# Weight magnitudes later in the queue, pattern scaling on VectorE, first row maxima in two bank pairs, and a new order of FC2

### What is the reference?

```python
xn = layernorm(x)
summary[c] = sum of xn over the 64 tokens that end at token 64*c, / 64   # c = 0 is token 0 alone
q = xn @ Wq + bq ; k = summary @ Wk + bk ; v = summary @ Wv + bv         # 16 heads of 64
attn = softmax(q k^T / 8, over chunks with 64*c <= position)
x = x + (attn v) @ Wo + bo

def block_quant(v):             # blocks of 32 along K
    e = floor(log2(max(amax(|block|), 2**-126)))
    return round(block / 2**(e-3)) * 2**(e-3)

def linear(x, w, b): return block_quant(x) @ block_quant(w).T + b
x = x + linear(gelu(linear(layernorm(x), w_fc, b_fc)), w_proj, b_proj)   # 1024 -> 4096 -> 1024
```

### Which lines change?

- The magnitudes of job n+1 are queued two steps later, inside the rounding of job n-1.
- The patterns are scaled on VectorE instead of GpSimd.
- The other tokens get a fifth buffer, in the place of `w_fc` job 7, which now waits for the end of the stream; the job list is reordered, and each of the last two steps of the stream advances the background by two steps instead of four.
- The selectors are loaded ahead of Wo, the maxima of slot 0 stand ahead of V and alternate between `psO`/`psT` and `psY`; the two attention output buffers change places.
- `wpT` chunks 8 to 11 are loaded ahead of the FFN; four chunks of FC2(0) stand ahead of FC1(1), four behind it.
- The last FC2 goes one accumulator at a time, into `psV`, `psS`, `psO`, `psT`, with the residual add and store of each behind it, and four output buffers for the last two groups.

```diff
@@ -215,7 +215,7 @@
     wfcT = at("wfcT", [128, NE, KT, 128], BF16, R1)
     lnb = [at(f"lnb{i}", [128, D], BF16, R1 + 32768 + 2048 * i) for i in range(3)]
     pats = at("pats", [128, 70, 32], BF16, R1 + 38912)
-    xs = [at(f"xs{i}", [128, 2, D], BF16, R1 + 43520 + 4096 * i) for i in range(4)]
+    xs = [at(f"xs{i}", [128, 2, D], BF16, R1 + (43520 + 4096 * i if i < 4 else 28672)) for i in range(5)]
 
 
     qT = at("qT", [128, NPAIR, TOK], BF16, R2)
@@ -258,7 +258,8 @@
     xam = at("xam", [128, 32], F32, R3 + 36864)
     xt = at("xt", [128, D], F32, R3 + 45312)
     xqTs = [at(f"xqT{i}", [128, KT, 256], BF16, o) for i, o in enumerate((R3 + 49408, R3 + 61696))]
-    ob = [at(f"ob{i}", [128, 512], F32, R3 + 69888 + 2048 * i) for i in range(2)]
+    ob = [at(f"ob{i}", [128, 512], F32, o) for i, o in
+          enumerate((R3 + 69888, R3 + 71936, R3, R3 + 2048))]
     hacc = at("hacc", [128, 256], F32, R3 + 77056)
     hpart = [at("hpart0", [128, 256], F32, R3 + 78080), at("hpart1", [128, 256], F32, R3 + 73984)]
     hM = at("hM", [128, 256], BF16, R3 + 79616)
@@ -296,8 +297,8 @@
         psY = psum("psY", 1024)
         psV = psum("psV", 512)
         psS = psum("psS", 512)
-        psO = psum("psO", 512)
-        psT = psum("psT", 512)
+        psOT = psum("psOT", 1024)
+        psO, psT = psOT[:, 0:512], psOT[:, 512:1024]
 
         def half_view(ps):
             return ps.bitcast(BF16).rearrange("p (j c) -> p j c", c=128)
@@ -350,12 +351,12 @@
         jobs = []
         for i in range(4):
             jobs += [("fc", i), ("pj", 2 * i), ("pj", 2 * i + 1)]
-        for i in range(4, 8):
+        for i in range(4, 7):
             jobs += [("fc", i), ("pj", 4 + i)]
-        for i in range(8, 16):
+        for i in range(7, 16):
             jobs.append(("fc", i))
             if i % 2:
-                jobs.append(("pj", 8 + i // 2))
+                jobs.append(("pj", 11 + (i - 7) // 2))
         job = {}
         n_pj = {"i": 0}
         n_fc = {"i": 0}
@@ -379,7 +380,7 @@
             hi = wst[k].bitcast(BF16)[:, 1::2]
             if kind == "fc":
                 u = wfcT[:, 2 * i:2 * i + 2].rearrange("p t j c -> p (t j c)")
-                free = st["stream_end"] if i >= 8 else []
+                free = st["stream_end"] if i >= 7 else []
             else:
                 b = n_pj["i"] % 2
                 n_pj["i"] += 1
@@ -423,7 +424,7 @@
                                         after=[t, gat_free[g]])
             yield
 
-        def weight_round(n):
+        def weight_round(n, then=None):
             kind, i = jobs[n]
             u = job[n, "u"]
             t = job[n, "max"]
@@ -456,6 +457,8 @@
             if n + 3 < len(jobs):
                 load_job(n + 3)
             yield
+            if then is not None:
+                then()
             t = op("vector", lambda E: E.tensor_tensor(out=u4, in0=u4, in1=mb, op=ALU.subtract), after=[t])
             trm_free[n % 2] = t
             job[n, "end"] = t
@@ -470,7 +473,7 @@
 
         def eligible(n):
             kind, i = jobs[n]
-            return kind == "pj" or i < 8 or bool(st["stream_end"])
+            return kind == "pj" or i < 7 or bool(st["stream_end"])
 
         def weights():
 
@@ -485,10 +488,15 @@
                         yield
                     weight_abs(n)
                 yield from weight_max(n)
-                if n + 1 < len(jobs) and eligible(n + 1):
-                    weight_abs(n + 1)
+                def ahead(n=n):
+                    if n + 1 < len(jobs) and eligible(n + 1):
+                        weight_abs(n + 1)
                 if due is not None:
-                    yield from weight_round(due)
+                    yield from weight_round(due, ahead)
+                else:
+                    ahead()
                 due = n
             yield from weight_round(due)
 
@@ -512,11 +520,11 @@
             k = t % 4
             xr_tok[t] = dma("gpsimd", f"xr{k}", xr[k], xown[128 * t:128 * t + 128, :], after=xr_free[k])
 
-        xs_free = [None] * 4
+        xs_free = [None] * 5
         xs_tok = {}
 
         def load_other(i):
-            k = i % 4
+            k = i % 5
             xs_tok[i] = dma("gpsimd", f"xs{k}", xs[k],
                             xoth[256 * i:256 * i + 256, :].rearrange("(t p) f -> p t f", p=128),
                             after=[xs_free[k]])
@@ -532,6 +540,7 @@
         load_own(3)
         load_job(1)
         load_other(3)
+        load_other(4)
         load_job(2)
 
         S_started = {}
@@ -569,7 +578,7 @@
         q_todo = []
 
         def other_stats(k):
-            b, kk = k % 4, k % 2
+            b, kk = k % 5, k % 2
             for c in range(2):
                 tv = op("vector", lambda E, c=c: E.bn_stats(
                     out=bnh[:, 6 * c:6 * c + 6], in_=xs[b][:, 0, 512 * c:512 * c + 512]),
@@ -636,11 +645,11 @@
             kk = k % 2
             for u in range(2):
                 t = 16 + 2 * k + u
-                tp = op("gpsimd", lambda E, u=u, t=t: E.tensor_scalar(
+                tp = op("vector", lambda E, u=u, t=t: E.tensor_scalar(
                     out=psc[kk][:, u, :], in0=pats[:, t, :], scalar1=rsa[kk][:, 1, u:u + 1], scalar2=None,
                     op0=ALU.mult), after=[rs_tok[k], t_pat, psc_free[kk]])
             if t in cross:
-                tp = op("gpsimd", lambda E: E.tensor_scalar(
+                tp = op("vector", lambda E: E.tensor_scalar(
                     out=psc[kk][:, 2, :], in0=pats[:, 64 + cross.index(t), :], scalar1=rsa[kk][:, 1, 1:2],
                     scalar2=None, op0=ALU.mult), after=[])
             psc_tok[k] = tp
@@ -650,11 +659,11 @@
             kk = k % 2
             s = tile_slot(16 + 2 * k)
             for u in range(2):
-                t = summary_mm(psc[kk][:, u, :], xs[k % 4][:, u, :], s, [psc_tok[k], xs_tok[k]])
+                t = summary_mm(psc[kk][:, u, :], xs[k % 5][:, u, :], s, [psc_tok[k], xs_tok[k]])
             if 16 + 2 * k + 1 in cross:
-                t = summary_mm(psc[kk][:, 2, :], xs[k % 4][:, 1, :], s + 1, [])
+                t = summary_mm(psc[kk][:, 2, :], xs[k % 5][:, 1, :], s + 1, [])
             psc_free[kk] = t
-            xs_free[k % 4] = t
+            xs_free[k % 5] = t
 
         def own_apply(k):
             kk = k % 2
@@ -712,7 +721,7 @@
 
         pend = None
         t_wv = None
-        pace = [(1, 1, 1) if k < 16 else (1, 1, 2) if k < NSTEP else (0, 0, 0) for k in range(NSTEP + 2)]
+        pace = [(1, 1, 1) if k < 16 else (1, 1, 2) if k < NSTEP - 2 else (1, 1, 0) if k < NSTEP else (0, 0, 0) for k in range(NSTEP + 2)]
         for k in range(NSTEP + 2):
             if 1 <= k <= NSTEP:
                 rstd(k - 1)
@@ -737,8 +746,8 @@
                 own_apply(k - 1)
             if k >= 2:
                 add_others(k - 2)
-                if k + 2 < NSTEP:
-                    load_other(k + 2)
+                if k + 3 < NSTEP:
+                    load_other(k + 3)
             background(pace[k][2])
             q_drain()
             if k < 4:
@@ -783,6 +792,74 @@
                 in1=bkr[:, 4 * half:4 * half + 4].unsqueeze(2).broadcast_to([128, 4, 128]), op=ALU.add),
                 after=[tk, t_bias]))
         t_k = kv_tok[1]
+        def load_sel(s):
+            return dma("gpsimd", f"sel{s % 2}", sel[s % 2],
+                       sel_in[128 * s:128 * s + 128, :].rearrange("p (m c) -> p m c", c=128),
+                       after=[t_smp, sel_free[s % 2]])
+        sel_free = [None, None]
+        sel_tok = {0: load_sel(0), 1: load_sel(1)}
+        background(2)
+        t_wo = dma("gpsimd", "WB", WB, wo_in.rearrange("(j p) n -> p j n", p=128), after=[tk])
+        background(2)
+        tmp_free = {"X": t_sm, "OT": None, "Y": kv_tok[1]}
+        o_free = [None, None]
+        o_bank = [psO, psT]
+        nm_state = {"pad": t_cm, "padf": None}
+        nmT_tok = {}
+        nmT_free = [None, None]
+        def tm_unit(s, i):
+            ps2, key = (psOT, "OT") if s == 0 and i % 2 == 0 else (psY, "Y") if s == 0 else (psX, "X")
+            u, hf = i // 2, i % 2
+            M = 32 * (s + 1)
+            tok = None
+            for par in range(2):
+                bank = ps2[:, 512 * par:512 * par + 4 * M].rearrange("p (m c) -> p m c", c=M)
+                for pm in range(4):
+                    m = 4 * hf + pm
+                    op("tensor", lambda E, par=par, m=m, pm=pm, bank=bank: E.matmul(
+                        bank[:, pm, :], qT[64 * par:64 * par + 64, m, 512 * s + 128 * u:512 * s + 128 * u + 128],
+                        kT[64 * par:64 * par + 64, m, 0:M], start=(pm == 0), stop=False,
+                        skip_group_check=True), after=[t_k, qT_tok[s], tmp_free[key]], sig=False)
+                tok = op("tensor", lambda E, par=par, bank=bank: E.matmul(
+                    bank[:, :, 32 * s:32 * s + 32], oneT[:, u, :],
+                    mneg.unsqueeze(1).broadcast_to([8, 4, 32]), start=False, stop=True,
```

(127 more changed lines are left out.)

### What does the profiler show before the change?

The page is one execution under the profiler, slowest core; times in us unless marked ns, Lnnn a source line. Parts: engine busy times, 40 slices in busy tenths (PEclk is TensorE's granted clock), DMA queues, the critical chain, the costliest instruction groups (busy, mean ns, idle before and its releaser), DMA issues.

```text
span 1018.8 us, 13681 instructions; the slowest of 8 cores (1007.5 to 1018.8 us)
## 1 busy us (share of the span) xinstructions
PE 759.8 (75%) x4541; PEld 418.8 (41%) x4566; DVE 675.8 (66%) x1039; ACT 405.9 (40%) x655; POOL 124.1 (12%) x184
## 2 busy tenths in 40 slices
PE   0237476472546777866697869999999999999983
PEld 0012132120312222322265745848485766758431
DVE  1667657766537776876556896978869696967601
ACT  2557667654326445554544420506041322314000
POOL 2133433221100001000000000001010100000001
PEclk9857697776755676777798979999999999999987
DMA  8898898959683254453595421303131231311023
GB/s 220 210 224 230 186 217 171 231 153 205 154 206 120 100 194 144 160 193 123 141 304 134 136 63 14 79 13 63 42 63 42 44 61 25 60 21 22 2 40 42
DMA packets 60023, 123.59 MB, mean 121 GB/s; under 512 B 22440, under 2 KB 28720, under 8 KB 55856
## 3 DMA queue, kind: packets, MB, share of 16 engines
q0 software_dynamic: 22960, 55.85, 26.9%
q1 hardware_dynamic: 36992, 66.84, 22.0%
HBM read 111.40 MB, written 25.17 MB: 134 GB/s over the span
## 4 chain that ended last, share of the span: by engine, by line
PE 53%; DMA 18%; DVE 12%; issue 7%; ACT 7%; SPq 1%; POOL 1%; DVEq 0%; ACTq 0%; POOLq 0%
PE psX L1165 11%; PE psY L1165 11%; DMA xs<-xoth 7%; PE psV L1115 5%; PE psS L1115 5%; PE psT L1115 4%; PE psO L1115 4%; DMA wst<-wpj_in 3%; DMA wst<-wfc_in 2%; DMA sel<-sel_in 2%; PE psY L698 2%; PE psO L893 2%; PE psT L893 2%; DVE wfcT L454 2%; PE psY L1115 1%
## 5 line engine op out<-in xcount | busy, mean ns | idle before, releaser
L1165 PE MATMUL psY<-wpT,hq 128*128 128x512 bf16 x512 | 153.8, 382 | 6.0 <-DVE ob L1180 6.0
L1165 PE MATMUL psX<-wpT,hq 128*128 128x512 bf16 x512 | 153.7, 382 | 0.6 <-DVE ob L1180 0.6
L698 PE MATMUL psY<-lnT,WA 128*128 128x512 bf16 x247 | 70.7, 438 | 64.9 <-ACT lnT L334 30.9
L1126 DVE TENSOR_REDUCE hpart<-h 128x256 f32<-128x1024 f32 x56 | 107.8, 1925 | 16.9 <-ACT h L1119 16.8
L1119 ACT ACTIVATE h<-psV,bfc 128x256 f32<-128x256 f32 x64 | 30.2, 473 | 197.4 <-PE psV L1115 190.3
L153 POOL DMA_DIRECT2D y<-ob x32 | 27.9, 992 | 432.4 <-DVE ob L1180 432.4
L1148 DVE TENSOR_TENSOR hq<-h,hM 128x1024 bf16<-128x1024 f32 x64 | 78.1, 1220 | 1.3 <-DVE hM L1139 0.7
L1165 PEld LDWEIGHTS psY<-wpT,hq 128*128 128x128 bf16 x512 | 50.4, 98 | 67.8 <-issue 8.3
L1165 PEld LDWEIGHTS psX<-wpT,hq 128*128 128x128 bf16 x512 | 50.3, 98 | 60.7 <-issue 2.7
L1115 PE MATMUL psV<-xqT,wfcT 128*128 128x256 bf16 x512 | 68.1, 277 | 5.0 <-ACT h L1119 2.6
L698 PEld LDWEIGHTS psY<-lnT,WA 128*128 128x128 bf16 x256 | 26.1, 108 | 103.0 <-issue 85.6
(11 more groups left out here) (137 smaller groups left out, 1334.2 us busy)
## 6 DMA issues: line engine op xcount, KB each, us to landing
xr<-xown POOLq DMA_DIRECT2D x32, 512.0 KB, 6.4
wst<-wfc_in SPq DMA_DIRECT2D x16, 1024.0 KB, 6.8
wst<-wpj_in SPq DMA_DIRECT2D x16, 1024.0 KB, 6.9
xs<-xoth POOLq DMA_DIRECT2D x24, 512.0 KB, 10.1
wpq_scr<-uq SPq DMA_DIRECT2D x16, 512.0 KB, 7.3
y<-xr POOLq DMA_DIRECT2D x16, 512.0 KB, 4.1
xt<-y SPq DMA_DIRECT2D x16, 512.0 KB, 3.7
wpT<-wpq_scr SPq DMA_DIRECT2D x16, 512.0 KB, 12.6
```

What stands on the lines that cost most here:

```text
L698: tq = op("tensor", lambda E, m=m, j=j, ps=ps, s=s: E.matmul(ps, WA[:, j, 128 * m:128 * m + 128], lnT[s % 2][:, j, :], start=(j == 0), sto ...
L1126: tr_ = op("vector", lambda E, c=c, dst=dst: E.tensor_reduce(out=dst, in_=h[:, 4 * c:4 * c + 4, :].rearrange("p e t -> p t e"), axis=AXX, ...
L1165: tk = op("tensor", lambda E, e=e, e4=e4, u=u, hf=hf, a=a: E.matmul(f2[a].rearrange("p (c n) -> p c n", n=64), hq[r][:, e4, 128 * u:128 * ...
```

### What were the times without the change?

| | |
|---|---|
| time, median of 3 runs | 1021.79 us (1020.13 to 1023.66) |
| the profiled execution | 1020.37 us |
| span of its slowest core | 1018.8 us (cores 1007.5 to 1018.8) |
| PE, DVE, ACT, POOL busy | 759.8, 675.8, 405.9, 124.1 us |
| PE idle before FC1 / FC2 to `psT` / `psY` | 8.1 / 6.0 us |
| ACT idle before `wfcT<-wst`, for the load | 60.7 us |
| PE's mean granted clock, 0 to 250 us | 0.78 of full speed |
| PE's mean granted clock, 300 to 500 us | 0.70 of full speed |
| PE's mean granted clock, 660 to 990 us | 0.99 of full speed |

### What was expected?

The prediction took no one engine as the bound: a transfer-bound stream, attention tied by waits between engines, a TensorE-bound FFN. Waits removed, 13 + 8 + 7 + 6 = 34 us, led from 1021.8 to 988 us, range 970 to 1004.

### Faster or slower?

The edit saved 5.9% of the run time.

The changed kernel took 962.45 us (median of 4 runs, 961.86 to 965.14) against 1022.72 us for the kernel before: a ratio of 0.9412, 95% interval 0.9375 to 0.9449, or 60 us less.

A forecast was written before the change was run, and what follows sets the result against it.

The forecast's parts named there:

- the end: Last group's FC2 and the tail behind it: about 6 us of waits and 7 to 8 us of tail go, say 13.
- FC1(1): Half of FC2(0) ahead of FC1(1) gives TensorE work during its 8.10 us wait behind a GELU; counted as 8 us.
- before the first scores: Ahead of attention: selectors first, maxima ahead of V and two bank pairs start scores about 11 us earlier; 7 kept.
- the stream: Token-reading stage: a fifth buffer and magnitudes no longer holding ScalarE's queue may give some 6 of 250 us.
- strongest way to a slower kernel: Stream and attention: VectorE waits for ScalarE, weight jobs move into attention; 40 us or more, about 1028 us; slower 0.04.

### Why the prediction had the right direction and too little of the gain

The prediction added four terms: 13 us at the end, 8 at FC1(1), 7 before the first scores and 6 in the stream, 34 us in all, for 988 us. The kernel took 962.45 us, 60 us less than before. One term was mis-sized, and it is most of the difference.

**The stream: 6 us predicted, 30.8 measured.** This is the main cause of the outcome. The stream is the first stage, in which the tokens are read; it ended at 256.2 us before and at 225.4 us in the changed kernel. The change lets ScalarE's queue run on there. The weight magnitudes are queued later, so they wait less at the head of the queue while token statistics, queries and buffer releases stand behind them: ScalarE's idle time in the stream fell by 28 us. With the magnitudes alone put back to their old place the kernel lost 30 of its 60 us (ratio to the kernel before 0.9706 instead of 0.9412). With the fifth token buffer alone taken away it lost 11 us (0.9516). The two need each other: with all else changed, the stream ended at 252.6 us with the new buffer but old magnitudes, at 240.3 with the new magnitudes but four buffers, and at 225.4 with both.

The step that failed is the size of this term. The prediction set "some 6 of 250 us" beside a busy share of the transfers of 0.88, with no working between the two. The same row held a larger estimate. A share of 0.88 leaves 30 of 250 us in which the transfer engines had nothing to do. By bytes, 204 GB/s over 250 us are 51.0 MB, and the best slices of the same stage moved 230 GB/s, at which 51.0 MB take 222 us, 28 us less. The changed kernel moved 227 GB/s at a share of 0.99 in its first 225 us. What left the engines idle stood in the list of ScalarE's waits in the kernel before: about 41 us ahead of the magnitudes and 21.5 us ahead of token statistics, in a queue with 148 us of work.

On finding such gaps, the Trainium skill ("Perfetto Trace Analysis", Identifying Performance Opportunities) says that the same gap over and over on the engine that should be saturated can mean too few buffers. The kernel with four buffers agrees, with 11 us lost; the larger part here was an order in a queue. The same page of the Trainium skill advises to judge transfers by HBM utilisation rather than by occupancy, against 358 GB/s per core on this chip. By that figure of the Trainium skill the 204 GB/s of the old stream are 57%. But the profile counts a load that converts f32 to bf16 by its bf16 bytes (see the last section). With the bytes read in their place the old stream ran at some 275 GB/s and the new one at 305 GB/s, estimates from the sizes of these loads. By the figure of the Trainium skill these are 77% and 85%, estimates too. Here the share of the transfer engines told more: 0.88 before, 0.99 in the changed kernel.

What made the early magnitudes costly was also told only in part, as a hold "behind a weight load". With them early, the largest of ScalarE's waits, 33.2 us in the stream on the slowest core, was for the buffer of a projection job that an earlier job's write-back had not yet left. Against the changed kernel the waits for this buffer grew by 15 us and those for weight loads by 8 us (medians of the cores). Yet the write-back is not the whole cause: with only the FC magnitudes early, which have no such buffer, 20 us were lost, and with only the projection's 23 us. Why the FC half alone costs that much was not settled.

**Pattern scaling on VectorE: worth nothing that could be measured.** The prediction's strongest way to a slower kernel was that VectorE's queue would wait for ScalarE in each of 24 steps, and that weight work pushed into attention would add to it, 40 us or more together. Put back on GpSimd alone, the scaling left the ratio at 0.9398 (0.9367 to 0.9428), and attention became shorter in the changed kernel, 199.3 us against 205.2.

**The end: 13 us predicted, 16.6 measured.** The prediction counted about 6 us of TensorE's waits for the previous group's adds in the last FC2, and 7 to 8 us of adds and stores behind the last matmul. The tail behind the last matmul became 7.1 us shorter, 16.4 to 9.3, and TensorE's waits in that stretch went from 6.7 us to none. The mechanism is the one that was read from the rows: other banks, four buffers, one add and one store behind the last matmul. What was left out is TensorE's clock after the waits. In the kernel before, right behind the waits of 4.30 and 1.68 us, two matmuls took 1.06 us; 4 us later they took 0.60:

```profile
973.64 1.06 PE L1165 MATMUL psX<-wpT,hq 128*128 128x512 bf16 x2
...
977.82 0.60 PE L1165 MATMUL psY<-wpT,hq 128*128 128x512 bf16 x2
```

The granted clock was 0.66 of full speed in mean between 970 and 980 us, so it stood at the lower of its two levels (1.2 and 2.4 GHz) for a part of them. From the first GELU of FC1(7) to the last matmul TensorE was busy for 85.1 us before and 82.2 us in the changed kernel, whose clock stayed at 1.00 (medians of the cores). These 3 us are most of what came on top of the 13.

**Before the first scores: 7 us predicted, 6.5 measured, in part by luck.** From the end of the stream to the first exponential it took 40.4 us before and 33.9 after. The prediction had expected 11 us there and attention to take 4 of them back. Attention won another 5.9 us instead. With the magnitudes early it lasted 205.6 us, as long as before (205.2), against 199.3, so that gain goes with the magnitudes too (one profile each).

**FC1(1): 8 us predicted, none in sum, for a reason of its own.** In the kernel before, TensorE waited 8.10 us in FC1(1) for a GELU, and the first half of FC2(0) was put ahead of FC1(1) to fill such waits. The order is worth about 6.5 us: with FC2(0) whole behind FC1(1) the old waits of 2.62 and 8.26 us came back, where the new order has one of 6.66 us for the first quantised chunk. But FC1(0) in the changed kernel became longer. With the old order put back, the time from its first matmul to the first GELU of FC1(1) is 68.9 us against 61.3 before. Up to FC1(2) TensorE waited 16.9 us before, 17.9 us in the changed kernel and 23.9 us with the old order put back (medians of the cores), and the stretch came out 1.3 us longer in the changed kernel than before. New in FC1(0) is a wait for the reload of the own tokens and their add (1.99 us in the changed kernel, 5.57 us with the old order put back; none in the trace of the kernel before), and the wait near its end was 8.49 instead of 6.19 us. The change loads four more chunks of the projection's weights ahead of this reload. On the slowest core it took 12.7 us from its issue to its landing in the changed kernel, with such chunks landing in the first 4 us of it, and 3.9 us before, where the last chunk had just landed. That the chunks delay it fits these times but was not tried.

### What carries over to other kernels?

Where transfers pace a stage at a busy share below one, divide the stage's bytes by the rate of its best slice: the time that this leaves over, and not a feeling for "almost saturated", is a first estimate of what better overlap can win (28 us here, 30.8 measured). Then look at the in-order queue that handles the stage's data, and ask which of its instructions wait for something that has nothing to do with the stage; queue those at a place where their input has landed. More buffers and a freer queue can be worth more together than apart: here the two undone singly moved the stream's end by 27 and 15 us, more than the 31 us that the whole change won there. And where a wait of TensorE is removed, look at its clock behind the wait too.

### What did the runs show of the hardware that was not expected?

In the stream the transfer engines' share reached its end at 235 and 236 GB/s. Busy time by stretch of the changed kernel:

```profile
40.00:80.00 40.00, 15.48 (x64) 5.72 (x65) 34.66 (x89) 23.57 (x38) 7.15 (x12) 0.74 1.04 235
80.00:120.00 40.00, 29.72 (x140) 11.19 (x139) 30.95 (x75) 31.04 (x48) 7.37 (x13) 0.87 1.03 235
120.00:160.00 40.00, 29.18 (x152) 11.41 (x151) 31.80 (x80) 32.03 (x51) 7.11 (x12) 0.87 1.04 236
```

Later in the same program, early in FC1(0), the same engines moved 323 GB/s at a share of 1.00. Most of this difference lies in how the rows count. The loads of other tokens and of the attention weights convert f32 to bf16, and the page lists them by what they write:

```profile
DMA packets 60021, 123.57 MB, mean 129 GB/s; under 512 B 22440, under 2 KB 28720, under 8 KB 55856
...
HBM read 111.40 MB, written 25.17 MB: 142 GB/s over the span
...
xs<-xoth POOLq DMA_DIRECT2D x24, 512.0 KB, 14.4
```

An `xs` load brings 256 tokens of 1,024 f32 values, which are 1,024 KB in HBM; and what HBM read and wrote, 136.6 MB, is more than the packets' 123.6. Between 40 and 160 us of the changed kernel the transfers that `sync` issues, which do not convert, moved 11.60 MB in 30.3% of the engines' time, or 319 GB/s, as fast as those in FC1(0). Those of `gpsimd` moved 16.52 MB in 73.1%, or 188 GB/s. Some 9.7 MB of these (13 `xs` and 11 weight loads) were converted; counted as read, the queue's rate is about 299 GB/s, an estimate from these sizes. So a row's GB/s must not be compared between stages with and without converting loads, and by this estimate the stream has no low ceiling of its own. What a converting load costs the engines was not tried by itself.
